# V as (sum - modes) - clamp, with the first subtraction on GpSimd, and network jobs of 12, 12 and 9 frequencies

**Profiler page.** The page is one execution under the profiler, slowest core; times in us unless marked ns, Lnnn a source line. Parts: engine busy times, 40 slices in busy tenths (PEclk is TensorE's granted clock), DMA queues, the critical chain, the costliest instruction groups (busy, mean ns, idle before and its releaser), DMA issues.

```text
span 465.2 us, 11537 instructions; the slowest of 8 cores (455.8 to 465.2 us)
## 1 busy us (share of the span) xinstructions
PE 437.0 (94%) x4816; PEld 365.7 (79%) x4816; DVE 302.9 (65%) x589; ACT 163.5 (35%) x272; POOL 132.3 (28%) x101
## 2 busy tenths in 40 slices
PE   2889999969999999999799799999999999999997
PEld 2888888668897798868566688888888888888885
DVE  0345667545577675757887687777777777777762
ACT  1456464723737455474522212121121212121210
POOL 0001505012040360502220443343434343343430
PEclk9999999989999999999989899999999999999999
DMA  7998454994459858487605699877786779873213
GB/s 197 337 314 264 151 199 150 344 278 187 188 177 318 308 184 271 144 322 285 192 24 182 222 292 335 275 240 218 219 251 200 255 252 270 265 235 135 90 54 128
DMA packets 49842, 104.13 MB, mean 224 GB/s; under 512 B 3072, under 2 KB 36096, under 8 KB 41856
## 3 DMA queue, kind: packets, MB, share of 16 engines
q1 hardware_dynamic: 49792, 103.40, 67.1%
HBM read 69.83 MB, written 33.55 MB: 222 GB/s over the span
## 4 chain that ended last, share of the span: by engine, by line
PE 87%; DVE 6%; DMA 3%; issue 3%; ACT 1%; SPq 0%; DVEq 0%
PE ps L430 13%; PE ps L409 12%; PE ps L407 12%; PE ps L408 12%; PE ps L467 7%; PE ps L460 6%; PE ps L401 6%; PE ps L478 5%; PE ps L441 3%; PE ps L443 3%; PE ps L442 3%; PE ps L451 2%; DMA xbuf<-xw 2%; DVE q L645 1%; DVE modes L635 1%
## 5 line engine op out<-in xcount | busy, mean ns | idle before, releaser
L407 PE MATMUL ps<-u_hi,fuse_hi 128*128 128x512 f32 x256 | 102.1, 399 | 0.6 <-DVE ot_even L676 0.6
L409 PE MATMUL ps<-u_hi,fuse_lo 128*128 128x512 f32 x256 | 101.9, 398 | 0.0
L408 PE MATMUL ps<-u_lo,fuse_hi 128*128 128x512 f32 x256 | 101.7, 397 | 0.0
L430 PE MATMUL ps<-cst,xbuf 128*64 128x66 f32 x2048 | 67.9, 227 | 14.5 <-DMA xbuf<-xw 8.5
L700 POOL TENSOR_TENSOR q<-q,q_cut 128x704 f32<-128x704 f32 x21 | 37.7, 1796 | 153.8 <-DVE q_cut L648 153.8
L629 DVE TENSOR_TENSOR Y_lo<-ps,Y_hi 128x528 fp32r<-128x528 f32 x64 | 45.2, 707 | 55.0 <-ACT Y_hi L534 54.4
L430 PEld LDWEIGHTS ps<-cst,xbuf 128*64 128x64 f32 x2048 | 64.7, 142 | 18.8 <-issue 18.1
L721 POOL TENSOR_TENSOR u_lo<-u_odd,u_hi 128x512 fp32r<-128x512 f32 x32 | 41.2, 1288 | 78.9 <-ACT u_hi L523 78.9
L721 POOL TENSOR_TENSOR u_lo<-fuse_raw,u_hi 128x512 fp32r<-128x512 f32 x32 | 41.2, 1288 | 64.0 <-ACT u_hi L523 64.0
L534 ACT ACTIVATE Y_hi<-ps 128x528 fp32r<-128x528 f32 x64 | 39.2, 612 | 55.9 <-PE ps L430 55.9
L409 PEld LDWEIGHTS ps<-u_hi,fuse_lo 128*128 128x128 f32 x256 | 48.3, 189 | 11.7
(11 more groups left out here) (42 smaller groups left out, 566.6 us busy)
## 6 DMA issues: line engine op xcount, KB each, us to landing
xbuf<-xw SPq DMA_DIRECT2D x31, 1024.0 KB, 7.0
et<-spill SPq DMA_DIRECT2D x64, 256.0 KB, 5.0
xbuf<-xp SPq DMA_DIRECT2D x16, 1024.0 KB, 8.9
out<-ot_even SPq DMA_DIRECT2D x8, 1024.0 KB, 6.5
spill<-E_hi SPq DMA_DIRECT2D x14, 512.0 KB, 4.2
spill<-E_lo SPq DMA_DIRECT2D x14, 512.0 KB, 4.0
out<-ot_odd SPq DMA_DIRECT2D x7, 1024.0 KB, 6.8
xbuf<-xw SPq DMA_DIRECT2D x2, 512.0 KB, 7.4
```

The costliest lines, as they stand in the source:

```text
L407: mm(mix_out(o), w_hi, u_hi[m % 2][:, k, :], start=(k == 0), stop=False)
L408: mm(mix_out(o), w_hi, u_lo[m % 2][:, k, :], start=False, stop=False)
L409: return mm(mix_out(o), w_lo, u_hi[m % 2][:, k, :], start=False, stop=(k == CB - 1))
L430: last = mm(y[:, :, c:c + KW], xc[:, chunk % XB, c0 + i, h0:h0 + H // 2], f_w, start=True, stop=True)
```

**Starting point.**

- median time (2 runs): 464.68 us (463.8 to 465.57)
- profiled execution: time / span of its slowest core: 467.03 us / 465.2 us
- spans of the 8 cores: 455.8 to 465.2 us
- busy share: TensorE, VectorE, ScalarE, GpSimd: 94%, 65%, 35%, 28%
- chain that ended last: TensorE, VectorE, DMA, issue: 87%, 6%, 3%, 3%
- 221 to 236 us: TensorE, VectorE, GpSimd busy; granted clock: 11.65, 11.69, 4.46 of 15 us; 0.89
- 236 to 248 us, the network of the last unit: 11.02, 10.65, 1.03 of 12 us; 1.00
- 268 to 465 us, the inverse transforms and mixes: 193.92, 139.44, 73.21 of 197 us; 1.00

**Task.**

```python
Z = rfft2(x, norm='ortho')                       # (4, 512, 128, 65)
h = gelu(complex_linear(Z, w1, b1))              # per block of 64 channels, real and imaginary part
y = complex_linear(h, w2, b2)
y = sign(y) * maximum(abs(y) - 0.01, 0)          # softshrink: y - clamp(y, -0.01, 0.01)
Z_out = where(low 64 x 33 frequencies, y, Z)
out = x + einsum('oc,bchw->bohw', fuse_w, irfft2(Z_out, norm='ortho'))
```

**Change tried.** The subtraction of the modes and that of the clamp change places. GpSimd takes q - Zt, written to V, as soon as the sum q is there, while VectorE clamps; VectorE then subtracts q_cut from V in place. This holds in the last unit too, where VectorE's own subtraction of q_cut goes. GpSimd waits, ahead of the first write of a pair of units, for the inverse transform that last read that part of V. In the last unit V of jobs 0 and 1 stands later in VectorE's order (behind the next job's add and clamp), and GpSimd forms the low part of one u piece ahead of each of its three subtractions. The jobs hold 12, 12 and 9 frequencies instead of 11 each; l1 and l2, the buffers and the waits follow. The diff, cut to its core:

```diff
@@ -37,11 +37,11 @@
 S1_C = 8
 S1_JOBS = BS // S1_C
 YB = 4
-KC = 11
-LN = KC * KH // 2
-L_JOBS = KW // KC
+
+KC = (12, 12, 9)
+KC_FIRST = (0, 12, 24)
+L_JOBS = len(KC)
 T_PAIRS = (6, 6, 5)
-T_FIRST = (0, 12, 24)
 KN = KW - 1
 I1_KW = 4
 I1_JOBS = KN // (2 * I1_KW)
@@ -125,7 +125,10 @@
     return steps
 
 
-DVE_STEPS = with_later("l2", "v", lambda job: 0 if job[2] == LAST else 3)
+
+LO_BEFORE = {(LAST, 0): 1, (LAST, 1): 1, (LAST, 2): 1}
+
+DVE_STEPS = with_later("l2", "v", lambda job: {0: 2, 1: 2, 2: 0}[job[1]] if job[2] == LAST else 3)
 ACT_STEPS = with_later("i2", "u", lambda job: 0 if job[1] >= FIRST else 2)
 
 
...
@@ -214,6 +217,9 @@
         def y_of(parts, j):
             return parts[:, j % YB, :, :, :].rearrange("p b r n -> p b (r n)")
 
+        def v_of(unit, j):
+            return V[:, KC_FIRST[j]:KC_FIRST[j] + KC[j], unit % 2 * BS:(unit % 2 + 1) * BS]
+
         def shrink_view(x):
             return x.rearrange("p (i c) -> p i c", c=BS)
 
...
@@ -447,7 +453,7 @@
                         pe.wait_ge(const_in, 16)
                     evacuated(("s2", CHUNKS - 1, u))
                     for i in range(T_PAIRS[j]):
-                        kw = min(T_FIRST[j] + 2 * i, KW - 2)
+                        kw = min(KC_FIRST[j] + 2 * i, KW - 2)
                         last = nc.tensor.transpose(slot(n)[:, i * P:(i + 1) * P],
                                                    Zt[:, u % 2, kw:kw + 2, :].rearrange("p m c -> p (m c)"), ident)
                 elif stage == "l1":
@@ -455,14 +461,15 @@
                     evacuated(("t", j, u))
                     if j == 0:
                         pe.wait_ge(wneg_ready, u // 2 + 1)
+                    width = KC[j] * KH // 2
                     for half in range(2):
-                        k0 = (2 * j + half) * LN
-                        last = mm(bank(n, half)[:, 0:LN], mlp_w[:, u // 2, u % 2, :],
-                                  modes[:, :, :].rearrange("p m k -> p (m k)")[:, k0:k0 + LN], start=True, stop=True)
+                        k0 = KC_FIRST[j] * KH + half * width
+                        last = mm(bank(n, half)[:, 0:width], mlp_w[:, u // 2, u % 2, :],
+                                  modes[:, :, :].rearrange("p m k -> p (m k)")[:, k0:k0 + width], start=True, stop=True)
                 elif stage == "l2":
 
                     evacuated(("l1", j, u))
-                    for i in range(KC):
+                    for i in range(KC[j]):
                         for ri in range(2):
                             last = mm(slot(n, ri * KH, (ri + 1) * KH)[:, i * BS:(i + 1) * BS], hid[:, j % 2, i * KH:(i + 1) * KH],
                                       mlp_w[:, u // 2, 2 + u % 2, ri * BS:(ri + 1) * BS], start=True, stop=True)
@@ -473,7 +480,7 @@
                 elif stage == "i1":
 
                     kw0 = 2 * I1_KW * j
-                    pe.wait_ge(v_ready, COUNT["l2", (kw0 + 2 * I1_KW - 1) // KC, 2 * u + 1])
+                    pe.wait_ge(v_ready, COUNT["l2", (kw0 + 2 * I1_KW - 1) // KC[0], 2 * u + 1])
                     for i in range(2):
                         last = mm(bank(n, i), g_h, V[:, kw0 + i * I1_KW:kw0 + (i + 1) * I1_KW, :], start=True, stop=True)
                 elif stage == "i2":
...
@@ -553,7 +560,8 @@
                 elif stage == "l1":
                     if COUNT[stage, j, u] > 2:
                         act.wait_ge(job_done, DONE[[job for job in JOBS if job[0] == "l2"][COUNT[stage, j, u] - 3]])
-                    copy(hid[:, j % 2, :].rearrange("p (b n) -> p b n", b=2), both(n, LN), ACT.Gelu,
+                    width = KC[j] * KH // 2
+                    copy(hid[:, j % 2, 0:2 * width].rearrange("p (b n) -> p b n", b=2), both(n, width), ACT.Gelu,
                          bias=bias1[:, u:u + 1]).then_inc(evac["h_act"], 1)
                 elif stage == "i0":
 
@@ -615,12 +623,10 @@
                 if stage == "v":
 
                     step = COUNT["l2", j, unit]
-                    if unit >= 2 and unit % 2 == 0 and j == 0:
-                        dve.wait_ge(job_done, DONE["i0", 0, unit // 2 - 1])
-                    dve.wait_ge(shrunk_ready, step)
-                    kws = slice(KC * j, KC * (j + 1))
-                    nc.vector.tensor_tensor(V[:, kws, unit % 2 * BS:(unit % 2 + 1) * BS], shrink_view(q[:, step % 2, :]),
-                                            Zt[:, unit % 2, kws, :], ALU.subtract).then_inc(v_ready, 1)
+                    dve.wait_ge(cut_ready, step)
+                    dve.wait_ge(shifted_ready, step)
+                    v = v_of(unit, j)
+                    nc.vector.tensor_tensor(v, v, shrink_view(q_cut[:, step % 2, 0:KC[j] * BS]), ALU.subtract).then_inc(v_ready, 1)
                     return
                 n = JOBS.index((stage, j, unit))
                 dve.wait_ge(job_done, DONE[stage, j, unit])
...
@@ -641,15 +647,12 @@
                         dve.wait_ge(v_ready, step - 2)
                     if step == 1:
                         dve.wait_ge(bias_in, 2 * 16)
-                    b = bias2[:, unit, :].unsqueeze(1).broadcast_to([P, KC, BS])
-                    nc.vector.tensor_tensor(shrink_view(q[:, step % 2, :]), shrink_view(slot(n)[:, 0:2 * LN]), b,
+                    b = bias2[:, unit, :].unsqueeze(1).broadcast_to([P, KC[j], BS])
+                    sums, cuts = q[:, step % 2, 0:KC[j] * BS], q_cut[:, step % 2, 0:KC[j] * BS]
+                    nc.vector.tensor_tensor(shrink_view(sums), shrink_view(slot(n)[:, 0:KC[j] * BS]), b,
                                             ALU.add).then_inc(evac["q_dve"], 1)
                     dve.wait_ge(evac["q_dve"], step)
-                    nc.vector.tensor_scalar(q_cut[:, step % 2, :], q[:, step % 2, :], -LAM, LAM, ALU.max, ALU.min).then_inc(cut_ready, 1)
-                    if unit == LAST:
-                        dve.wait_ge(cut_ready, step)
-                        nc.vector.tensor_tensor(q[:, step % 2, :], q[:, step % 2, :], q_cut[:, step % 2, :],
-                                                ALU.subtract).then_inc(shrunk_ready, 1)
+                    nc.vector.tensor_scalar(cuts, sums, -LAM, LAM, ALU.max, ALU.min).then_inc(cut_ready, 1)
                 else:
                     s = unit * I1_JOBS + j
                     dve.wait_ge(evac["e_act"], s + 1)
@@ -690,19 +693,33 @@
                 w = mlp_w[64:128, cb, :, 0:BS]
                 nc.gpsimd.tensor_scalar(w, w, -1.0, None, ALU.mult).then_inc(wneg_ready, 1)
 
+            def lower_u(m, k):
+                pool.wait_ge(uhi_ready, TURN[m, k] + 1)
+                if m >= 2:
+                    pool.wait_ge(mix_done, (m - 1) * CB)
+                nc.gpsimd.tensor_tensor(u_lo[m % 2][:, k, :], u[m % 2][:, k, :], u_hi[m % 2][:, k, :].bitcast(fp32),
+                                        ALU.subtract).then_inc(ulo_ready, 1)
+
             pool.wait_ge(w_in, 16)
             negate(0)
             pool.wait_ge(wneg_ready, 1)
-            for unit in range(LAST):
+            lowered = 0
+            for unit in range(UNITS):
                 for j in range(L_JOBS):
                     step = COUNT["l2", j, unit]
-                    pool.wait_ge(cut_ready, step)
-                    nc.gpsimd.tensor_tensor(q[:, step % 2, :], q[:, step % 2, :], q_cut[:, step % 2, :],
-                                            ALU.subtract).then_inc(shrunk_ready, 1)
+                    for n in range(LO_BEFORE.get((unit, j), 0)):
+                        lower_u(*PIECES[lowered + n])
+                    lowered += LO_BEFORE.get((unit, j), 0)
+                    if unit >= 2 and unit % 2 == 0:
+                        last_read = ("i1", j + 1, unit // 2 - 1) if j + 1 < L_JOBS else ("i0", 0, unit // 2 - 1)
+                        pool.wait_ge(job_done, DONE[last_read])
+                    pool.wait_ge(evac["q_dve"], step)
+                    nc.gpsimd.tensor_tensor(v_of(unit, j), shrink_view(q[:, step % 2, 0:KC[j] * BS]),
+                                            Zt[:, unit % 2, KC_FIRST[j]:KC_FIRST[j] + KC[j], :], ALU.subtract).then_inc(shifted_ready, 1)
                     if step == 2:
                         pool.wait_ge(later_w_in, 16)
                     if step in (2, 3, 4):
-                        pool.wait_ge(shrunk_ready, step)
+                        pool.wait_ge(shifted_ready, step)
                         negate(step - 1)
                         pool.wait_ge(wneg_ready, step)
                     k = step - 4 * L_JOBS - 1
...
@@ -714,12 +731,8 @@
                         nc.gpsimd.tensor_tensor(fuse_lo[:, k, :], fuse_raw[:, k, :], fuse_hi[:, k, :].bitcast(fp32),
                                                 ALU.subtract).then_inc(fuse_lo_ready, 1)
 
-            for m, k in PIECES:
-                pool.wait_ge(uhi_ready, TURN[m, k] + 1)
-                if m >= 2:
-                    pool.wait_ge(mix_done, (m - 1) * CB)
-                nc.gpsimd.tensor_tensor(u_lo[m % 2][:, k, :], u[m % 2][:, k, :], u_hi[m % 2][:, k, :].bitcast(fp32),
```

(13 more changed lines are left out.)

**Effect.** Change in run time: +1.7%.

The changed kernel takes 473.34 us, the kernel before 465.52 us on the same chips: ratio 1.0172, 95% interval 1.0148 to 1.0195. It is slower by about 8 us, in the direction forecast, but above the range of 463.0 to 471.0 us. The slowest core of the profiled execution has a span of 470.1 us (before 465.2).

The account below looks back on a forecast made before the run. TensorE was taken to bound the kernel, busy 437.0 of 465.2 us. A last-unit delay of 3.0 us, less about 0.4 us from unit 6's shorter job 2, gave 464.7 + 2.6 = 467.3 us, range 463.0 to 471.0.

Parts of the forecast that it names:

- Units 0 to 6 would show no change: Units 0 to 6: TensorE has other work, matmul columns per unit stay the same, so no change in time.
- V of job 0 would wait behind job 1's sum and clamp: Last unit: V of job 0 stands behind job 1's add and clamp; the 3.0 us delay goes to the end.
- The size of that wait: Last unit: add 0.97, clamp 0.63, V 1.04 us; V of job 0 ready near 242.0, transform before at 239.76.
- TensorE at its full rate: Last unit, after V of job 0: inverse transform 1.9, third network job 1.2, mix 2.1 us, ending at 247.3.
- V of job 1: Last unit: ready near 248.6, after job 2's add and clamp, about 1.3 us after TensorE runs out of work.
- 0.4 us back from the shorter job 2 of unit 6: End of unit 6: its shorter job 2 gives back about 0.4 us of the 3.0 us delay.
- The shift: Last unit: the three remaining transforms end at 254.1 instead of 251.1, and these 3.0 us go to the end.
- The way to the other side: Unit 6's shorter VectorE chain closes TensorE's gap before 231.8 us, clock stays high, GpSimd hides more: 463 us.

**Why the prediction was right in direction and wrong in size.**

**The main cause.** In the last unit (the last block of 64 channels), V of job 0 (its first group of frequencies), on which all later work of that unit hangs, is ready 7.34 us after the unit's first sum instead of 3.3 to 4.0. TensorE stands idle for 4.8 us, its clock falls, V of job 1 comes late as well, and the first matmul on the spilled modes that are loaded again behind this unit comes 7.3 us later (30.2 instead of 22.9 us after the first sum). With the last unit's operations put back as before, and the rest of the change kept, the kernel took 464.58 us, ratio 0.9968 to the kernel before, so nothing is lost elsewhere. V of job 0 is late for two reasons, which build on each other:

- Its place in VectorE's order, behind the sum and clamp of job 1. With V right behind its own job the ratio fell from 1.0172 to 1.0042; the kernel before with nothing but this place changed had 1.0126 (two executions, 1.0075 to 1.0177).
- VectorE and GpSimd, which can't run these operations at the same time. At its new place V meets GpSimd's subtraction of job 1 and its row is 2.55 us long instead of 0.95. With GpSimd made to wait for V, and V at the same place, the ratio was 1.0044.

Either one taken away brings back about three quarters of the loss, so the shares don't add up: the place is what creates the worst of the meetings.

The prediction, point by point:

1. **Units 0 to 6 would show no change: right in the outcome.** The first sum of the last unit starts at 231.0 us instead of 230.5 in the mean of the cores, and at 229.3 to 230.3 in five other kernels with these units as changed. That VectorE's V would take 1.48 us there instead of 0.97 in the mean (2.57 where it begins behind a GpSimd subtraction of 768 elements, 0.95 beside an idle GpSimd) was not foreseen; TensorE has other work in those units.
2. **V of job 0 would wait behind job 1's sum and clamp, and the delay would go through the reload to the end: right as a mechanism.** TensorE still waits for the reload of the spilled modes (2.1 us), and the part behind it lasts as long as before (206.1 and 206.7 us).
3. **The size of that wait: the first term that was mis-sized.** The forecast had V of job 0 ready 5.7 us after the first sum, with job 1's clamp and V of job 0 at 0.63 and 1.04 us, their mean lengths in the kernel before, scaled to 12 frequencies; that the two engines could hold each other up was put at nothing. In place of these stood 1.16 and 2.55 us, and V was ready after 7.34 us. The Trainium skill's page "SBUF — State Buffer" (section "SBUF: two separate sides") says that VectorE and GpSimd share a port pair as an exclusive lock, held for a whole instruction by whichever starts first, on VectorE's side an operation in a 2-port mode or, against a GpSimd operation that reads SBUF, one with two SBUF inputs, and that the other then fully blocks. The trace agrees: V ends 0.82 us behind GpSimd's subtraction, a little less than its own 0.95 us, while the sum that reads PSUM takes 0.96 us beside GpSimd or not. The kernel before showed it too, on six of its eight cores, though not on the slowest one, which its profile page shows (core 0, GpSimd's u piece and then VectorE's clamp):

```profile
229.56 1.27 POOL L721 TENSOR_TENSOR u_lo<-fuse_raw,u_hi 128x512 fp32r<-128x512 f32 x1 [1.51 <-ACT u_hi L523]
```

```profile
229.96 1.26 DVE L648 TENSOR_SCALAR q_cut<-q 128x704 f32<-128x704 f32 x1
```

   The clamp, 0.53 us alone, takes 1.26 us and ends 0.39 us behind the u piece.

4. **TensorE at its full rate: the second mis-sized term.** The first inverse transform and the third network job were put at 1.9 and 1.2 us, and a fall of the clock behind the new wait at nothing. Behind the wait they took 3.75 and 2.08 on the slowest core, where the granted clock was 0.50 from 240 to 244 us, and all that follows in VectorE's order (the split, sum and clamp of job 2, V of job 1) moves with them. With five extra matmuls put into the wait, the first transform took 1.98 us.
5. **V of job 1: mis-sized in the same way.** Put at 12.3 us after the first sum, it came at about 16.9. Of these 4.6 us, 1.6 come from V of job 0, 1.9 from the slower transform, and the last 1.1 from V of job 1 standing behind GpSimd's subtraction of job 2 (2.84 us for the V operations of jobs 1 and 2).
6. **0.4 us back from the shorter job 2 of unit 6: not in that way.** From that job's sum to the last unit's first it is 11.2 us on every core after the change, and before it 11.3 us on six cores and 12.9 on the two where TensorE's clock had fallen. So 0.1 us came back on six cores, and 1.7 us on two by the clock.

The shift was put at 3.0 us on the profile's slowest core; with 4.6 us more it is 7.6. Measured were 7.7 us between the slowest cores (22.2 and 29.9 us from the first sum to the matmul behind the reload) and 7.3 in the mean of the cores.

The way to the other side was that the TensorE gap ahead of the last unit's network closes and the clock stays high there. The gap did not close, but the clock did stay high. TensorE at the first two network operations of the last unit, before (core 1):

```profile
231.78 2.49 PE L460 MATMUL ps<-modes,mlp_w 128*128 128x352 f32 x4 [1.89 <-DVE fuse_raw L607]
234.20 2.06 PE L467 MATMUL ps<-mlp_w,hid 128*64 128x64 f32 x44
```

and after (core 7):

```profile
230.34 1.56 PE L467 MATMUL ps<-modes,mlp_w 128*128 128x384 f32 x4 [1.64 <-DVE fuse_raw L615]
231.83 1.62 PE L474 MATMUL ps<-mlp_w,hid 128*64 128x64 f32 x48
```

Before, the clock had fallen at this point on two of eight cores, the slowest among them, and in the kernel before with only the place of V changed on three of eight; in none of the six kernels with units 0 to 6 as changed did it fall on any core. So this gain came about, but it was at most 1.7 us on such cores, far less than the loss behind it. Whether the shorter gap or the other operations of the change keep the clock up, no run shows.

**What to carry to other kernels.**

Before work goes to GpSimd beside VectorE, lay out both engines' operations in time and ask of each VectorE operation whether all its inputs come from SBUF; two-input operations and clamps of that kind count as serial with GpSimd here, at up to the sum of both lengths (V 2.55 instead of 0.95 us, the clamp 1.16 instead of 0.56). An operation that releases the bottleneck engine belongs right behind the data it needs, ahead of other work of its engine, even if its engine then waits: with V right behind its own job VectorE waited 1.8 us for GpSimd, and the kernel took 467.83 instead of 473.34 us. Where a sum gives TensorE a new wait of some microseconds, add a second bound with the matmuls behind it at half the clock, as here 3.75 instead of 1.95 us for the first inverse transform.

**What the runs showed of the hardware that was not expected.**

Added waits made a kernel faster: with GpSimd held back in the last unit until VectorE had written V, it took 467.8 instead of 473.34 us. A blocked operation is not shown as waiting; its row only gets longer (V 2.55 instead of 0.95 us, the clamp 1.16 instead of 0.56 us), so a mean that rises faster than the elements do (V 957 to 1519 ns in the mean, with as many elements in sum) is the sign to look for. TensorE's clock fell behind waits of 2.6 us on six of eight cores and not on the other two (first transform 2.66 to 3.58 us against 1.95), in the same execution of the kernel in which GpSimd waits for V; with V right behind its own job it fell behind waits of 2.7 us on four of eight.
